# Residual sums of the closing row stage: from GpSimd additions to identity products in PSUM with a ScalarE copy

**Trace summary.** The page is one execution under the profiler, slowest core; times in us unless marked ns, Lnnn a source line. Parts: engine busy times, 40 slices in busy tenths (PEclk is TensorE's granted clock), DMA queues, the critical chain, the costliest instruction groups (busy, mean ns, idle before and its releaser), DMA issues. The chain is left out here.

```text
span 5047.0 us, 57326 instructions
## 1 busy us (share of the span) xinstructions
PE 2328.9 (46%) x13807; PEld 2143.3 (42%) x13807; DVE 3382.1 (67%) x11258; ACT 2283.5 (45%) x5624; POOL 3076.5 (61%) x2488
## 2 busy tenths in 40 slices
PE   3775666678878864432433000275664000004453
PEld 3664665678767863331322000275654000004453
DVE  6886556557778766765665788555553777766775
ACT  3664222222268864442443222365553344446675
POOL 3555777756455504873863776388886777535766
PEclk9999777779978876555555555577777555556676
DMA  5986777678778843444986576344543455534332
GB/s 181 308 302 226 235 226 227 201 246 294 261 217 248 240 138 104 135 146 103 202 201 198 107 170 149 116 101 90 102 90 52 159 177 183 173 138 114 99 99 58
DMA packets 556169, 860.17 MB, mean 170 GB/s; under 512 B 321902, under 2 KB 332733, under 8 KB 555836
## 3 DMA queue, kind: packets, MB, share of 16 engines
q1 hardware_dynamic: 324364, 534.49, 32.7%
q0 software_dynamic: 110224, 165.34, 17.6%
q10 hardware_dynamic: 121248, 156.68, 8.6%
HBM read 483.02 MB, written 375.89 MB: 170 GB/s over the span
## 5 line engine op out<-in xcount | busy, mean ns | idle before, releaser
L1326 POOL DMA_INDIRECT gat_G<-gt,IDR x588 | 780.1, 1327 | 440.1 <-POOLq L75 196.0
L1016 POOL DMA_INDIRECT a_gcn_G<-h,IDX x392 | 406.5, 1037 | 354.6 <-PE ps L1086 196.3
L1069 ACT ACTIVATE a_gcn_DG<-ident,META 128x128 f32<-128x128 f32 x588 | 180.9, 388 | 647.5 <-DVE a_gcn_S L1047 647.1
L1084 PE MATMUL ps<-a_gcn_S,a_gcn_G 128*96 128x128 f32 x1176 | 281.6, 329 | 219.0 <-issue 102.9
L1824 POOL DMA_INDIRECT res<-att_O,IDR x196 | 322.0, 1643 | 97.3 <-issue 56.4
L526 POOL DMA_INDIRECT find_S<-search,find_kc x196 | 198.4, 1012 | 226.3 <-DVE find_kc L520 174.6
L2277 PE MATMUL ps<-ident,tl_SPR 128*96 128x128 f32 x196 | 48.7, 424 | 618.8 <-DVE tl_SPR L2268 585.3
L1403 PE MATMUL ps<-ident,gat_N 128*96 128x128 f32 x392 | 96.8, 425 | 479.3 <-DVE gat_N L1379 479.3
L2277 PEld LDWEIGHTS ps<-ident,tl_SPR 128*96 128x96 f32 x196 | 35.3, 195 | 631.9 <-DVE tl_SPR L2268 615.0
L826 PE MATMUL ps<-r_h_W,r_h_HT 97*128 97x96 f32 x1568 | 284.4, 354 | 41.2 <-ACT r_h_HT L775 28.2
L1084 PEld LDWEIGHTS ps<-a_gcn_S,a_gcn_G 128*96 128x96 f32 x1176 | 207.4, 209 | 223.3 <-issue 155.8
(11 more groups left out here) (484 smaller groups left out, 8941.9 us busy)
## 6 DMA issues: line engine op xcount, KB each, us to landing
hx<-r_h_XH ACTq DMA_DIRECT2D x56, 672.0 KB, 4.6
h<-r_h_O ACTq DMA_DIRECT2D x112, 336.0 KB, 4.3
a_gcn_DR<-in_dst_lin SPq DMA_DIRECT2D x84, 448.0 KB, 7.3
nr<-gat_N SPq DMA_DIRECT2D x84, 364.0 KB, 4.3
res<-zero_zero SPq DMA_DIRECT2D x85, 350.0 KB, 9.0
gt<-r_gt_O ACTq DMA_DIRECT2D x56, 364.0 KB
gt<-gat_O SPq DMA_DIRECT2D x56, 364.0 KB, 2.9
nd_R<-res SPq DMA_DIRECT2D x28, 700.0 KB, 6.8
```

What stands on the lines that cost most here:

```text
L1016: po.indirect_dma_start(out=G[:, k, c, :], out_offset=None, in_=table, in_offset=bass.IndirectOffsetOnAxis(ap=rows_of[:, n * C + c:n * C + ...
L1084: last = nc.tensor.matmul(z, rows_, S[:, k, c, :], start=True, stop=not gcn)
L1326: po.indirect_dma_start(out=G[:, b, c, :], out_offset=None, in_=table, in_offset=bass.IndirectOffsetOnAxis(ap=index[:, n * C + c:n * C + c ...
```

**Old kernel.**

| quantity | value |
|---|---|
| time, median of three runs | 5049.77 us (5043.77 to 5058.07) |
| the profiled execution's own time | 5048.76 us |
| its span in the profile | 5047.0 us |
| mean granted TensorE clock over the span | 0.691 of full speed |
| first and last start of the node rows' statistics (28 chunks) | 3946.6 and 4532.1 us |
| busy from 4200 to 4300 us, inside the stage | PE 8.70, VectorE 77.70, ScalarE 43.05, GpSimd 77.32 us; granted clock 0.50; DMA share 0.56, 183 GB/s |

**Task.**

```python
h = jnp.maximum(_layernorm(x, axis=-1), 0.0)
x = x + _L2_gnn_ref(h, ...)        # h + res, where res = sum(exp_s * v) / (sum(exp_s) + 1e-8) per head
h = jnp.maximum(_layernorm(x, axis=-1), 0.0)
x = x + _L3_gnn_ref(h, ...)        # x + h + h_new / edge_count
```

**Patch.** The sums x + h leave GpSimd in both works. TensorE now multiplies X by the identity into PSUM and adds the product of the identity with H onto it (float32; two column groups a chunk in `tail_rows`, three in `node_rows`), and ScalarE copies the sums from PSUM into SBUF, for the nodes into a new buffer `Y` of three chunks. The product of R with the reciprocals in `node_rows` moves from GpSimd to VectorE, into `stats`. GpSimd keeps the gathers alone. The order and the lags of the steps change on every engine, what each step waits for changes with them, and the store of `base` becomes a step of its own.

```diff
--- before.py
+++ after.py
@@ -2040,17 +2040,18 @@
     nc, d, out = g["nc"], g["d"], g["out"]
-    st = Stage(nc, "nd", ["ld0", "ld1", "st0", "st1", "rb", "mu", "var", "root", "nb", "h", "y"], [])
+    st = Stage(nc, "nd", ["ld0", "ld1", "st0", "st1", "st2", "var", "root", "nb", "h", "y", "sm"], [])
     C2, WM = 2 * C, D + HEADS
     w = Work(st, NCH // 2)
     A = st.sb("A", [P, 2, C2, D])
     R = st.sb("R", [P, 2, C2, WM])
     X = st.sb("X", [P, 2, C2, D])
     H = st.sb("H", [P, 2, C2, D])
+    Y = st.sb("Y", [P, 3, C2, D])
     S6 = st.sb("S6", [P, C2, 6])
-    rb = st.sb("rb", [P, 2, C2, HEADS])
+    rb = st.sb("rb", [P, C2, HEADS])
     small = st.sb("small", [P, 2, 5, C2])
-    ld, sto = [st["ld0"], st["ld1"]], [st["st0"], st["st1"]]
+    ld, sto = [st["ld0"], st["ld1"]], [st["st0"], st["st1"], st["st2"]]
     def rows_of(table, n, first):
         return table[first + n * C2 * P:first + (n + 1) * C2 * P, :].rearrange("(p c) d -> p c d", c=C2)
@@ -2060,26 +2061,19 @@
         sp.dma_start(A[:, n % 2], rows_of(d["yn"], n, 0)).then_inc(ld[n % 2], 16)
         sp.dma_start(R[:, n % 2], rows_of(d["res"], n, EP)).then_inc(ld[n % 2], 16)
-    def shares(v, n):
+    def stats(v, n):
         k = n % 2
         v.wait_ge(ld[k], 32 * (n // 2 + 1))
-        v.wait_ge(st["mu"], max(n - 1, 0))
-        v.tensor_scalar(rb[:, k], R[:, k, :, D:WM], 1.0e-8, None, ALU.add)
-        v.drain()
-        v.reciprocal(rb[:, k], rb[:, k]).then_inc(st["rb"], 1)
-
-    def scaled(po, n):
-        k = n % 2
-        po.wait_ge(st["rb"], n + 1)
-        po.wait_ge(st["y"], max(n - 1, 0))
-        po.tensor_tensor(X[:, k].rearrange("p c (h e) -> p c h e", h=HEADS),
-                         R[:, k, :, 0:D].rearrange("p c (h e) -> p c h e", h=HEADS),
-                         over(rb[:, k].unsqueeze(3), [P, C2, HEADS, HC]), ALU.mult).then_inc(st["mu"], 1)
-
-    def stats(v, n):
-        k = n % 2
-        v.wait_ge(st["mu"], n + 1)
-        v.wait_ge(st["h"], max(n - 1, 0))
+        v.wait_ge(st["sm"], max(n - 1, 0))
+        v.drain()
+        v.tensor_scalar(rb[:], R[:, k, :, D:WM], 1.0e-8, None, ALU.add)
+        v.drain()
+        v.reciprocal(rb[:], rb[:])
+        v.drain()
+        v.tensor_tensor(X[:, k].rearrange("p c (h e) -> p c h e", h=HEADS),
+                        R[:, k, :, 0:D].rearrange("p c (h e) -> p c h e", h=HEADS),
+                        over(rb[:].unsqueeze(3), [P, C2, HEADS, HC]), ALU.mult)
+        v.drain()
         v.tensor_tensor(X[:, k], X[:, k], A[:, k], ALU.add)
         v.drain()
         norm_stats(v, st, X[:, k], small[:, k], S6)
@@ -2096,29 +2090,43 @@
     def apply(act, n):
         k = n % 2
         act.wait_ge(st["nb"], n + 1)
-        act.wait_ge(sto[k], 16 * (n // 2))
+        act.wait_ge(st["sm"], max(n - 1, 0))
         for c in range(C2):
             last = act.activation(H[:, k, c, :], X[:, k, c, :], ACT.Relu, bias=small[:, k, 4, c:c + 1],
                                   scale=small[:, k, 2, c:c + 1])
         last.then_inc(st["h"], 1)
-    def sum_y(po, n):
+    pieces = ((0, 5, 2048), (5, 10, 2560), (10, 14, 3072))
+
+    def sum_y(pe, n):
         k = n % 2
-        po.wait_ge(st["h"], n + 1)
-        po.tensor_tensor(H[:, k], H[:, k], X[:, k], ALU.add).then_inc(st["y"], 1)
+        pe.wait_ge(st["h"], n + 1)
+        pe.wait_ge(st["y"], n)
+        for a, b, at in pieces:
+            z = g["ps"][:, at:at + (b - a) * D]
+            nc.tensor.matmul(z, g["ident"][:], X[:, k, a:b, :].rearrange("p c d -> p (c d)"), start=True, stop=False)
+            last = nc.tensor.matmul(z, g["ident"][:], H[:, k, a:b, :].rearrange("p c d -> p (c d)"), start=False, stop=True)
+        last.then_inc(st["sm"], 1)
+
+    def keep_y(act, n):
+        act.wait_ge(st["sm"], n + 1)
+        act.wait_ge(sto[n % 3], 16 * (n // 3))
+        for a, b, at in pieces:
+            last = act.activation(Y[:, n % 3, a:b, :].rearrange("p c d -> p (c d)"), g["ps"][:, at:at + (b - a) * D], ACT.Copy)
+        last.then_inc(st["y"], 1)
     def store(sp, n):
         sp.wait_ge(st["y"], n + 1)
-        sp.dma_start(rows_of(out, n, 0), H[:, n % 2]).then_inc(sto[n % 2], 16)
+        sp.dma_start(rows_of(out, n, 0), Y[:, n % 3]).then_inc(sto[n % 3], 16)
     def end_sp(sp):
-        for k in (0, 1):
-            sp.wait_ge(sto[k], 16 * (NCH // 4))
+        for k in range(3):
+            sp.wait_ge(sto[k], 16 * ((NCH // 2 + 2 - k) // 3))
     w.on("sync", (load, 0), (store, 4), after=end_sp)
-    w.on("vector", (stats, 2), (shares, 1), (shift, 2))
-    w.on("scalar", (root, 2), (apply, 2))
-    w.on("gpsimd", (sum_y, 3), (scaled, 1))
+    w.on("vector", (shift, 2), (stats, 1))
+    w.on("scalar", (keep_y, 3), (apply, 2), (root, 1))
+    w.on("tensor", (sum_y, 2))
     return w
@@ -2129,7 +2137,7 @@
     nc, d = g["nc"], g["d"]
     st = Stage(nc, "tl", ["g0", "g1", "g2", "g3", "sc0", "ld0", "ld1", "ld2", "sb0", "sb1", "sh0", "sh1",
-                          "cv", "cr", "cn", "ch", "var", "root", "nb", "h", "ba", "sp", "tr", "ht"], [])
+                          "cv", "cr", "cn", "ch", "var", "root", "nb", "h", "ba", "sp", "tr", "ht", "sm"], [])
     w = Work(st, pool=dict(g0=16 * C * 6, g1=16 * C * 5, g2=16 * C * 5, g3=16 * C * 5, sc0=32))
     base = dict(COUNTED)
     F, ps, ident, RG = g["FL"], g["ps"], g["ident"], g["RG"]
@@ -2212,7 +2220,7 @@
     def stats(v, m):
         k, b = m % 2, m % 3
         v.wait_ge(ld[b], 32 * (m // 3 + 1))
-        v.wait_ge(st["ba"], max(m - 2, 0))
+        v.wait_ge(st["sm"], max(m - 2, 0))
         v.tensor_scalar(rb[:], R[:, b, :, D:WM], 1.0e-8, None, ALU.add)
         v.drain()
         v.reciprocal(rb[:], rb[:])
@@ -2245,22 +2253,36 @@
         n, k, b = chunk_of(m), m % 2, m % 3
         act.wait_ge(st["nb"], m + 1)
         act.wait_ge(st["sp"], max(m - 1, 0))
-        act.wait_ge(st["ba"], max(m - 1, 0))
         act.activation(FN[:, k, :, 0:C - 1], over(F["same_next"][:, n * C:n * C + C - 1].unsqueeze(1), [P, D, C - 1]), ACT.Copy)
         for c in range(C):
             last = act.activation(HD[:, k, :, c], X[:, b, c, :], ACT.Relu, bias=MK[:, k, 1, c:c + 1],
                                   scale=MK[:, k, 0, c:c + 1])
         last.then_inc(st["h"], 1)
-    def tail_sum(po, m):
+    def tail_sum(pe, m):
         k, b = m % 2, m % 3
-        po.wait_ge(st["h"], m + 1)
-        po.wait_ge(sb_[k], 16 * (m // 2))
-        po.tensor_tensor(BA[:, k], X[:, b], HD[:, k].rearrange("p e c -> p c e"), ALU.add).then_inc(st["ba"], 1)
+        pe.wait_ge(st["h"], m + 1)
+        pe.wait_ge(st["ba"], m)
+        for tiles, at in zip(groups, (1024, 1536)):
+            cs = slice(tiles[0], tiles[-1] + 1)
+            z = ps[:, at:at + len(tiles) * D]
+            nc.tensor.matmul(z, ident[:], X[:, b, cs, :].rearrange("p c d -> p (c d)"), start=True, stop=False)
+            last = nc.tensor.matmul(z.rearrange("p (c e) -> p c e", e=D), ident[:], HD[:, k, :, cs].rearrange("p e c -> p c e"),
+                                    start=False, stop=True)
+        last.then_inc(st["sm"], 1)
+
+    def keep_base(act, m):
+        k = m % 2
+        act.wait_ge(st["sm"], m + 1)
+        act.wait_ge(sb_[k], 16 * (m // 2))
+        for tiles, at in zip(groups, (1024, 1536)):
+            cs = slice(tiles[0], tiles[-1] + 1)
+            last = act.activation(BA[:, k, cs, :].rearrange("p c d -> p (c d)"), ps[:, at:at + len(tiles) * D], ACT.Copy)
+        last.then_inc(st["ba"], 1)
     def spread(v, m):
         n, k = chunk_of(m), m % 2
-        v.wait_ge(st["ba"], m + 1)
+        v.wait_ge(st["sm"], m + 1)
         v.scalar_tensor_tensor(out=HD[:, k, :, C - 1], in0=SPR[:, 1 - k, :, 0], scalar=F["same_next"][:, n * C + C - 1:n * C + C],
                                in1=HD[:, k, :, C - 1], op0=ALU.mult, op1=ALU.add)
         v.drain()
@@ -2285,10 +2307,12 @@
             act.wait_ge(st["tr"], 2 * m + h + 1)
             act.activation(HT[:, k, cols], ps[0:D, cols], ACT.Copy).then_inc(st["ht"], 1)
+    def store_base(sp, m):
+        sp.wait_ge(st["ba"], m + 1)
+        sp.dma_start(run_rows(d["base"], chunk_of(m)), BA[:, m % 2]).then_inc(sb_[m % 2], 16)
+
     def store(sp, m):
         n, k = chunk_of(m), m % 2
-        sp.wait_ge(st["ba"], m + 1)
-        sp.dma_start(run_rows(d["base"], n), BA[:, k]).then_inc(sb_[k], 16)
         sp.wait_ge(st["ht"], 2 * m + 2)
         sp.dma_start(d["hdt"][:, n * CR:(n + 1) * CR], HT[:, k]).then_inc(sh[k], 16)
@@ -2297,11 +2321,11 @@
             sp.wait_ge(sb_[k], 16 * (ECH // 2))
             sp.wait_ge(sh[k], 16 * (ECH // 2))
-    w.on("sync", (load, 0), (store, 4), after=end_sp)
-    w.on("gpsimd", (tail_sum, 2), (gather, 0), before=begin_po, after=end_po)
-    w.on("vector", (stats, 1), (spread, 2), (shift, 1), before=begin_v)
-    w.on("scalar", (turned, 3), (root, 1), (apply, 1), before=begin_act)
-    w.on("tensor", (turn, 2))
+    w.on("sync", (load, 0), (store_base, 4), (store, 5), after=end_sp)
```

(4 more changed lines are left out.)

**After the run.** The kernel now needs 3.3% less time.

| quantity | before | after |
|---|---|---|
| time, median of six runs each | 5046.45 us | 4876.40 us |
| range of the runs | 5035.72 to 5058.07 us | 4869.88 to 4885.74 us |
| ratio, with its 95% interval | | 0.9666 [0.9648, 0.9684] |
| span of the profiled execution | 5047.0 us | 4877.1 us |

The account below looks back on a forecast made before the run. VectorE was to bound the turn at 17.0 - 4.0 + 1.8 = 14.8 us, taken as 15.6; 28 x (21.3 - 15.6) = 160 us less, a few returning in the drain, gave 4890 us, range 4850 to 4950.

Parts of the forecast that it names:

- A closed loop through the store of `base` sets the turn, and the change opens it: Tails and node rows: GpSimd's sum waits for the store of `base`, then VectorE for the sum; 21.3 us a turn.
- VectorE bounds the turn, at 14.8 us: Stage after the change: VectorE's own work, 17.0 us less 4.0 plus 1.8, sets the turn at 14.8 us.
- Without GpSimd's operations VectorE has 4.0 us a turn less: VectorE in the stage: the 2.70 us addition at L2224 falls to about 0.8; with small operations 4.0 us off.
- The product costs VectorE 1.8 us: Node rows' product with the reciprocals, moved to VectorE: twice L2220 undisturbed, some 1.8 us a turn.
- TensorE takes 7.5 us a turn, up to twice that: New identity products: 4032 columns at 1.87 ns each, 7.5 us a turn, up to twice that at the lower clock.
- At the lower clock the loop of sum, copy and relu has 16.5 us: Node rows: sum, copy, relu, next sum take 10 + 1.5 + 5 = 16.5 us if TensorE runs at the lower clock.
- Slower, if strided products ran at half the rate of the lower clock: Tails' products reading HD by a stride, serial with copy and relu: over 22 us a turn, about 5085 us; chance 0.04.
- A few microseconds return in the drain: End of the stage: a few of the 160 us saved are lost again in a longer drain.

**Why the time came out as predicted, and which step of the reasoning did not hold.**

The main cause: before, each of the stage's 28 turns took 21.59 us, held by two things that hide each other. Transfers: a chunk could not be written before a store issued in the same turn had landed. And GpSimd's two additions and its product, which hold many of VectorE's operations up while they run. The change removes both, and VectorE's own work is left, 15.17 us a turn. With three buffers for both stores (`base` of the tails and the output of the node rows) and nothing else the kernel took 0.9902 of the time before; with GpSimd's operations cut to one element and the stores left as they were, 0.9918, and even that may come from the shorter sum in the loop through `base` (0.19 in place of 1.93 us); with both, 0.9555. The gain is neither the one nor the other: the two alone add up to 1.8%, together they give 4.45%, and the kernel after keeps 3.34%, as VectorE does the product there (1.56 us a turn).

Point by point:

- *A closed loop through the store of `base` sets the turn, and the change opens it.* Half right, and the step that failed. That loop was there (a third buffer for the output alone changed nothing, 1.0001 [0.9985, 1.0017]), but it was not the only one: the relu of the node rows waits for the output's store of the same turn, and reaches VectorE through ScalarE's copy and root. With a third buffer for `base` alone the kernel was slower, 1.0059 [1.0038, 1.0079], and VectorE waited some 4.1 us a turn for that second path (86.9 us in 21 waits). In the trace before, the path could be read: ScalarE stood 210.9 us for the output's store in 24 waits, more than GpSimd's 117.3 us for `base`. The prediction took the wait that was named last ahead of VectorE and did not ask what would end last without it. It cost nothing in the sum only because the change gives the nodes three output buffers as well; that was luck, as the prediction names these buffers but no loop that needs them. The stage's groups before:

```profile
L2101 ACT ACTIVATE nd_H<-nd_X,nd_small 128x96 f32<-128x96 f32 x392 | 143.3, 453 | 218.2 <-DMA out<-nd_H 210.9 <-DVE nd_small L632 7.2
...
L2259 POOL TENSOR_TENSOR tl_BA<-tl_X,tl_HD 128x672 f32<-128x672 f32 x28 | 54.1, 1933 | 117.3 <-DMA base<-tl_BA 117.3
```

- *VectorE bounds the turn, at 14.8 us.* Right: 15.17 us, VectorE 90% busy from 4000 to 4300 us and never waiting longer than 0.4 us from 3980 to 4320 us.
- *Without GpSimd's operations VectorE has 4.0 us a turn less.* Right for this pair of kernels: the addition of 672 elements fell from 2700 to 858 ns (forecast 0.8 us), and the busy time of all of VectorE's operations in the stage by some 4.2 us a turn (17.2 to 14.6 us, of which the new product is 1.6). But that is the hold-up while VectorE also waited for transfers. With the transfers out of the way and the additions still on GpSimd, it was 6.8 us in one turn. Putting two additions of no use back on GpSimd beside the kernel after made the turn 4.2 us longer (19.34 us).
- *The product costs VectorE 1.8 us.* 1.56 us measured.
- *TensorE takes 7.5 us a turn, up to twice that.* Inside the bounds, but by luck: the four products took 114.8 + 104.1 + 76.2 + 42.7 = 337.8 us for 28 turns, 12.1 us a turn. The row that 1.87 ns a column was read from counts 1176 instructions, and they make 588 products of 128 columns, one for each operation of VectorE that reads the result:

```profile
L1084 PE MATMUL ps<-a_gcn_S,a_gcn_G 128*96 128x128 f32 x1176 | 281.6, 329 | 219.0 <-issue 102.9
...
L1103 DVE SCALAR_TENSOR_TENSOR a_gcn_ZT<-a_gcn_XM,a_gcn_ZT,ps 96x128 f32<-96x128 f32 x588 | 201.8, 343 | 32.6 <-issue 7.7
```

Every such float32 product stands in the trace as two instructions, also the new ones (x168 for three in each of 28 turns). So the row gives 3.74 ns a column, 15.1 us a turn for 4032 columns and up to 30 us by the same doubling, and TensorE could have bounded the turn. The new products are much cheaper than that row. Of 480 columns, in the kernel after:

```profile
4150.84 1.97 PE L2107 MATMUL ps<-nd_X,ident 128*128 128x480 f32 x2 [3.79 <-ACT nd_H L2095]
...
4154.12 0.97 PE L2107 MATMUL ps<-nd_X,ident 128*128 128x480 f32 x2
```

That is 4.1 ns a column at a granted clock of 0.50 (the lower level, 1.2 GHz), just after TensorE had stood idle for the relu, and 2.0 ns at 1.00 (the upper level, 2.4 GHz), further on in the same series of products. These happen to lie near the 1.87 ns and its double.

- *At the lower clock the loop of sum, copy and relu has 16.5 us.* It stayed under VectorE's turn: in the turn shown the node sum took 6.4 us (4150.84 to 4157.19), the copy 1.4 and the relu 5.1, and TensorE waits 91.6 us in 23 turns for the relu. From 4000 to 4300 us the mean granted clock is 0.84, where it was 0.50 before and TensorE busy for 24.4 us in place of 222.6.
- *Slower, if strided products ran at half the rate of the lower clock.* They did not: by the prediction's figures that is 7.5 ns a column, and the products that read by a stride took 4.0 (1.53 us for 384 columns, below).
- *A few microseconds return in the drain.* 12.0 us did, and some 9.4 us that the prediction does not have came off at the start of the stage. The forecast of 4890 us lay 14 us too high mainly because the turn gave more: 27 x 6.42 = 173.3 us in place of 28 x 5.7 = 160 us, as the turn before was 21.59 us on average, not the 21.3 us of the one that was read, and the turn after 15.17, not 15.6 us.

On the hold-up, the Trainium skill, page "SBUF — State Buffer", section "Who interferes with whom", says that VectorE and GpSimd share a pair of ports, taken whole for the length of an instruction, and that a VectorE operation with two SBUF inputs blocks against a GpSimd one that reads SBUF. The traces agree: VectorE operations of 0.17 us with two inputs last 2.39 or 3.26 us and end with GpSimd's, while the tails' statistics, with one input, take 246 ns a piece before, where those from 4212.64 us ran beside GpSimd's product (4211.98 to 4214.88), and 246 ns after.

**What to carry to other kernels.**

Where a stage waits for the landing of a store in each turn, list every engine's wait for a transfer, not just the one nearest the bounding engine, and ask of each what would end last without it: loops of nearly equal length must be opened together, and opening one alone can even cost time (here 0.6%). Count the price of a GpSimd operation in what VectorE loses beside it, since work that nobody waits for can still set the time; moving it to engines with room (here TensorE and ScalarE) pays only once the transfers no longer hide that loss.

**What the runs showed of the hardware that was not expected.**

A product whose moving operand is read with a stride is slower. In the stage after, the identity product of `tl_X`, whose elements lie side by side, and that of `tl_HD`, read at every seventh element, have the same shape (groups with shapes kept apart, 4150 to 4170 us):

```profile
L2270 PE MATMUL ps<-tl_HD,ident 128*128 128x384 f32 x2 | 1.5, 856 | 0.0
...
L2269 PE MATMUL ps<-tl_X,ident 128*128 128x384 f32 x2 | 0.8, 487 | 0.0
...
L2108 PE MATMUL ps<-nd_H,ident 128*128 128x384 f32 x2 | 0.8, 486 | 0.0
```

One product of 384 columns takes 1.53 us (from 4158.44) against 0.81 us (from 4157.79), 1.9 times as long, both at a granted clock of 1.00. That `tl_HD` adds onto what stands in PSUM is not the reason: the product of `nd_H` does that too, from elements side by side, and takes 0.81 us (from 4156.38). The Trainium skill's page "SBUF — State Buffer", section "Door 1: The DMA port swizzle", says that a stride is free only while reads share a line of 16 bytes, four float32 elements; here the step is seven, and the trace agrees; no run here tried another step.

The hold-up also reaches an operation with a single input: a `TENSOR_SCALAR` on 14 elements a partition lasted 3.60 us, from 4152.63 to about the end of GpSimd's addition at 4156.19, in the kernel with three buffers for both stores; the median of its 28 turns is 3604 ns, and 174 ns in the kernel before.
